# Feed-forward tiles split ahead of their scale chains, and a two-operation scaling on GpSimd

### What does this kernel compute?

```python
def bitlinear(x, w):                      # layer 0, feed-forward
    xn = layer_norm(x)
    x_hat = absmax_quant(xn)              # clip at +-128 of the row's largest value
    w_hat = ternarize_weights(w)          # sign(round(w / mean|w|)) * mean|w|
    return jnp.einsum('bsd,od->bso', x_hat, w_hat)
h = bitlinear(x, w_fc)                    # 512 -> 2048
h = jax.nn.gelu(h, approximate=False)
return bitlinear(h, w_proj)               # 2048 -> 512
...
scores = jnp.einsum('bhsr,bhlr->bhsl', q_r, k_r)   # layer 1, attention to the context
attn = jax.nn.softmax(scores, axis=-1)
ctx_c = jnp.einsum('bhsl,bld->bhsd', attn, kv_rope)
```

### What was edited?

VectorE's list: `hidden_low(0)` now stands ahead of `hidden_scales(0)`; `hidden_low(3)` and the split of the second folded query matrix stand ahead of `scales(3, 0, T - 1)`, and `normalise` ahead of `hidden_scales(3)`. TensorE's list: the transposes of hidden tile 2 stand behind `down0(1)` instead of behind its first 24 matmuls. GpSimd's list: the scaling of the probabilities has a second operation, a multiplication with 1.0.

```diff
@@ TensorE, down0
-                    if t == 1 and f == 12:
-                        hidden_transposed(2)
@@ TensorE
             down0(0)
             up0(3)
             down0(1)
+            hidden_transposed(2)
             fold_queries(0, 0)
             down0(2)
@@ VectorE
             hidden_means(1)
+            hidden_low(0)
             hidden_scales(0)
-            hidden_low(0)
             hidden_clipped(1)
@@ VectorE
             fold_low1(("w3", 0, 0))
-            scales(3, 0, T - 1, 1e-5)
             hidden_low(3)
             fold_low1(("w3", 0, 1))
+            scales(3, 0, T - 1, 1e-5)
+            normalise(nx, 0, T - 1)
             hidden_scales(3)
-            normalise(nx, 0, T - 1)
@@ GpSimd
                 for i in (0, 1):
-                    last = pool.tensor_scalar(pw[:, b % 4, i, :], pw[:, b % 4, i, :], mxs[:, u + 4 + i:u + 5 + i], None, ALU.mult)
+                    last = pool.tensor_scalar(pw[:, b % 4, i, :], pw[:, b % 4, i, :], mxs[:, u + 4 + i:u + 5 + i], 1.0, ALU.mult, ALU.mult)
```

### Where does the old version spend its time?

The page is one execution under the profiler, slowest core; times in us unless marked ns, Lnnn a source line. Parts: engine busy times, 40 slices in busy tenths (PEclk is TensorE's granted clock), DMA queues, the critical chain, the costliest instruction groups (busy, mean ns, idle before and its releaser), DMA issues.

```text
span 605.0 us, 7531 instructions
## 1 busy us (share of the span) xinstructions
PE 546.1 (90%) x2802; PEld 433.6 (72%) x2802; DVE 355.1 (59%) x725; ACT 270.0 (45%) x500; POOL 186.0 (31%) x182
## 2 busy tenths in 40 slices
PE   6789999899799999999999999858588999989997
PEld 3555666767588787789798787648566777767875
DVE  5487379788868974465564556771646434354410
ACT  4755313278926245553554544314135544654300
POOL 5500200311563023443243255606020242685000
PEclk9999999999799899999999999987899999999999
DMA  8430233070150301402120110301002432110000
GB/s 355 167 127 2 79 130 139 1 278 1 41 228 2 113 36 56 179 1 87 65 86 0 45 44 6 127 0 49 0 1 97 162 141 96 48 49 1 1 35 36
DMA packets 7380, 47.08 MB, mean 78 GB/s; under 512 B 816, under 2 KB 1072, under 8 KB 4272
## 3 DMA queue, kind: packets, MB, share of 16 engines
q1 hardware_dynamic: 7344, 46.59, 20.3%
HBM read 45.54 MB, written 1.05 MB: 77 GB/s over the span
## 4 chain that ended last, share of the span: by engine, by line
PE 63%; DVE 18%; ACT 11%; issue 4%; POOL 3%; DMA 1%; SPq 0%; DVEq 0%; ACTq 0%
PE bank L460 12%; PE bank L462 11%; PE bank L461 11%; PE bank L542 4%; PE bank L691 3%; DVE STG L1757 2%; PE bank L471 2%; PE bank L787 2%; PE bank L971 2%; PE bank L970 2%; PE bank L969 2%; PE bank L712 1%; PE bank L702 1%; PE bank L750 1%; POOL STG L1846 1%
## 5 line engine op out<-in xcount | busy, mean ns | idle before, releaser
L1878 POOL TENSOR_SCALAR PW<-PW,CONST 128x256 f32<-128x256 f32 x64 | 58.4, 924 | 96.3 <-DVE CONST L1668 87.1
L1817 POOL TENSOR_TENSOR RING<-STG,RING 128x512 fp32r<-128x512 f32 (+1 forms) x33 | 39.4, 1222 | 78.8 <-ACT RING L1254 78.8
L1317 DVE TENSOR_TENSOR PTW<-bank,PTW 128x512 fp32r<-128x512 f32 x32 | 22.1, 690 | 46.9 <-ACT PTW L1014 46.9
L1757 DVE TENSOR_TENSOR STG<-STG,bank 128x512 f32<-128x512 f32 x33 | 22.5, 682 | 36.2 <-ACT STG L1282 36.1
L1846 POOL TENSOR_SCALAR STG<-STG,CONST 128x512 f32<-128x512 f32 x24 | 19.1, 819 | 76.3 <-DVE CONST L1487 76.3
L1227 ACT ACTIVATE PW<-bank,CONST 128x256 f32<-128x256 f32 x32 | 15.2, 474 | 56.0 <-DVE CONST L1660 55.9
L691 PE MATMUL bank<-PJT,HT 128*128 128x512 f32 x128 | 34.7, 431 | 5.6 <-issue 4.2
L460 PE MATMUL bank<-XT,RING 128*128 128x512 f32 x88 | 35.3, 402 | 4.8 <-POOL RING L1817 2.9
L691 PEld LDWEIGHTS bank<-PJT,HT 128*128 128x128 f32 x128 | 26.6, 211 | 12.0 <-issue 6.1
L462 PE MATMUL bank<-XT,RING 128*128 128x512 f32 x88 | 34.3, 390 | 0.0
L461 PE MATMUL bank<-XT,RING 128*128 128x512 f32 x88 | 34.3, 390 | 0.0
(11 more groups left out here) (305 smaller groups left out, 1567.2 us busy)
## 6 DMA issues: line engine op xcount, KB each, us to landing
STG<-in_queries SPq DMA_DIRECT2D x4, 2176.0 KB, 8.4
STG<-in_mlp SPq DMA_DIRECT2D x11, 704.0 KB, 4.2
STG<-in_values SPq DMA_DIRECT2D x4, 1280.0 KB, 5.6
STG<-in_fc SPq DMA_DIRECT2D x4, 1024.0 KB, 5.9
STG<-in_pj SPq DMA_DIRECT2D x4, 1024.0 KB, 5.1
STG<-in_fold_qk SPq DMA_DIRECT2D x1, 2048.0 KB, 11.3
STG<-in_fold_vo SPq DMA_DIRECT2D x1, 2048.0 KB, 7.3
WDF<-in_wd SPq DMA_DIRECT2D x2, 1024.0 KB, 6.9
```

Of the source, the lines that this page charges most:

```text
L1317: dve.tensor_tensor(dst, psum(x)[:, :] if src is None else src, high.bitcast(F32), ALU.subtract).then_inc(*freed(x))
L1757: dve.tensor_tensor(hh[k % 2], sg[k % 2], bank[bank_of[x] + 1][:, :], ALU.mult).then_inc(*freed(x))
L1817: last = pool.tensor_tensor(dst[:, s], raw[:, s], high[:, s].bitcast(F32), ALU.subtract)
L1878: last = pool.tensor_scalar(pw[:, b % 4, i, :], pw[:, b % 4, i, :], mxs[:, u + 4 + i:u + 5 + i], None, ALU.mult)
```

### How fast was the old version?

| | before |
|---|---|
| median of three runs | 609.51 us |
| profiled execution | 607.12 us, its span 605.0 us |
| granted TensorE clock, mean | 0.974 |
| busy TensorE matmul | 546.1 us (90%) |
| busy VectorE | 355.1 us (59%) |
| busy ScalarE | 270.0 us (45%) |
| busy GpSimd | 186.0 us (31%) |

### What did the forecast say?

The prediction took TensorE as the busy engine where the change acts, twice standing still for late VectorE subtractions: 609.5 - 7 (feed-forward moves, of about 8) - 1.5 (GpSimd) = 601.0 us, range 597.0 to 605.0.

### What happened to the run time?

Change in run time: -1.7%.

The changed kernel takes 598.69 us (median of four runs, 597.97 to 600.15), the kernel before 609.63 us beside it (609.34 to 611.28). The ratio is 0.9834, with a 95% interval of 0.9803 to 0.9865: 10.9 us less. A second measurement gave 598.05 against 608.66 us, ratio 0.9829 (0.9790 to 0.9869). The profiled execution took 597.97 us, its span is 595.8 us.

What follows compares the result with a forecast made beforehand.

Steps and rivals of the forecast that it cites:

- The wait ahead of the first down block: First feed-forward layer, tile 0: with the subtractions first, the block starts near 158.3 instead of 161.84 us, 3.5 us gained.
- The speed of that block: First down block's 32 matmuls: up to 2.4 us more if it runs at 7.54 us instead of 9.99.
- The last tile: End of first feed-forward layer: next norm's scale chain, 2.3 us, and 1.33 us of idle move off TensorE's path.
- The limit by VectorE's other work: First feed-forward layer: VectorE's other chains become the limit for part, so 7 of about 8 us are counted.
- The transposes of tile 2: First feed-forward layer: moved behind the block, they hide the later wait for the clipped tile 2; no separate size given.
- The estimate of 450 ns: GpSimd's scaling of 256 columns: two operations should take about 450 ns instead of 924, judged by another line's 819 for 512.
- the rival: Attention loop: second operation costs GpSimd 59 us more, it paces at 3.7 us a step, some 614 us; slower 0.05.
- The gain was counted as 1.5 us: GpSimd's shorter scaling, mostly off the path: 1.5 us at the attention loop's start and in a few of its steps.

### Why was the prediction right?

The prediction was 601.0 us in a range of 597.0 to 605.0; the kernel took 598.69 us. The direction and the mechanism were right, and the gain was put 2.4 us too low by the medians.

**The main cause.** The change gains because TensorE no longer waits, in the first feed-forward layer, for a VectorE subtraction that stood behind scale operations nobody needed yet. With all the moves but GpSimd's line as before, the kernel took 600.78 us against 608.66, which is 7.9 of the 10.6 us that the whole change gained beside it (598.05 us). The stage from the last hidden products to the start of the attention shrank from 67.33 to 58.64 us: TensorE's idle time in it from 6.4 to 1.6 us, and its busy time, at the same work, from 60.89 to 57.06 us. One move carries most of it: with the subtractions of tile 0 alone put ahead of that tile's scale chain, the kernel took 599.64 us against 609.01, and the stage 60.10 us.

**The wait ahead of the first down block** was sized at 3.5 us. Measured from the start of the last hidden products, the block began after 6.32 us before and after 2.79 us with the change: 3.53 us. Right. In the kernel before, the profile puts the end of this idle time down to `issue`, that is, to no releaser that it shows; that VectorE's subtraction held the block is shown by the move of tile 0's subtractions alone, which gave the same 2.79 us. Part of the wait goes with GpSimd's work at that time, which the prediction didn't see. Timelines of TensorE, ScalarE, VectorE and GpSimd in the kernel before:

```profile
155.52 2.09 PE L661 MATMUL bank<-FCT,XT 128*128 128x512 f32 x8
...
156.92 0.56 ACT L1014 CAST HT<-bank 128x512 fp32r<-128x512 f32 x1
...
157.73 0.58 DVE L1340 SCALAR_TENSOR_TENSOR CONST<-CONST 128x1 f32<-128x1 f32 x1
...
159.02 0.63 DVE L1340 SCALAR_TENSOR_TENSOR CONST<-CONST 128x1 f32<-128x1 f32 x1
...
160.35 0.22 DVE L1340 SCALAR_TENSOR_TENSOR CONST<-CONST 128x1 f32<-128x1 f32 x1
...
148.62 11.69 POOL L1846 TENSOR_SCALAR STG<-STG,CONST 128x512 f32<-128x512 f32 x16 [25.07 <-DVE CONST L1487]
```

ScalarE's first copy was there at 157.48, so VectorE could have begun then. The one-column operations with two column operands took about 0.6 us each while GpSimd was rounding weights, up to 160.31, and 0.22 us right after. The chain lasted from 157.12 to 161.0, 3.9 us; in the changed kernel it runs from 160.25 to 162.4, behind GpSimd's work, in 2.2 us. No run took GpSimd's work away, so this part rests on the rows alone.

The Trainium skill, page "SBUF — State Buffer", section "Who interferes with whom", says that a VectorE instruction with two SBUF inputs contends with a GpSimd instruction that reads SBUF, and that whoever comes second waits. By that rule these one-column operations, which read two SBUF operands, should stretch beside GpSimd; the trace agrees, with 0.58 to 0.63 us against 0.22.

**The speed of that block** was said to return up to 2.4 us if the idle stretch had cost it. It took 7.54 instead of 9.99 us, 2.45 us less. The cause was shown by filling the idle time with 15 matmuls whose result is overwritten: the block then started no earlier, 6.31 us behind the start of the last hidden products, and took 7.59 us. The windows of the kernel before show the fall (us from and to, length, busy us and count of PE, PEld, DVE, ACT and POOL, granted clock, DMA share and GB/s):

```profile
157.00:160.00 3.00, 0.60 (x3) 0.18 (x1) 2.76 (x10) 3.00 (x7) 3.00 (x5) 1.00 0.00 0
160.00:161.00 1.00, 0.00 (x0) 0.00 (x0) 0.89 (x4) 1.00 (x1) 0.31 (x1) 0.62 0.00 0
161.00:166.00 5.00, 4.16 (x10) 3.32 (x11) 2.69 (x6) 5.00 (x5) 0.00 (x0) 0.50 0.37 101
166.00:167.00 1.00, 1.00 (x4) 0.81 (x3) 1.00 (x1) 0.93 (x2) 0.00 (x0) 0.50 0.89 383
167.00:172.00 5.00, 5.00 (x23) 4.05 (x23) 2.78 (x5) 0.00 (x0) 2.13 (x2) 0.99 0.99 417
```

TensorE did nothing from about 157.6 on; the granted clock went from its full level, 2.4 GHz, to the half, 1.2 GHz, between 160 and 161, and came back only about 167, some 5 us into the block.

**The last tile.** The prediction moved the chain of the next norm's scales, 2.3 us, and the 1.33 us of idle ahead of the last down block off TensorE's path. These are not two gains: of the 2.3 us that VectorE spent on the chain, only the 1.33 us showed as idle time on TensorE. VectorE's chain in the kernel before, its first and last operation, ahead of the subtractions at 206.67:

```profile
204.30 0.16 DVE L1362 TENSOR_SCALAR CONST<-CONST 128x3 f32<-128x3 f32 x1
...
206.47 0.16 DVE L1333 SCALAR_TENSOR_TENSOR CONST<-CONST 128x3 f32<-128x3 f32 x1
```

The idle did go. What the prediction did not name is the 1.6 us by which the last block's 24 matmuls became faster (7.34 to 5.71 us): the granted clock had fallen there too, to 0.52 at 208 us. This is the term that was left out: the stage was expected to gain about 7 of a possible 8 us and gained 8.6. With the last tile's edit alone the stage was 3.67 us shorter, 2.8 us of it behind the first block. But the last block ran as fast, 5.74 us, when only tile 0's subtractions were moved, with its 1.33 us of idle still ahead of it. Either edit brought this speed back, so their gains don't add: 7.23 and 3.67 us in the stage alone, 8.62 us in the whole change. The limit by VectorE's other work, for which the prediction kept back 1 of its 8 us, was real: the last product is added at 209.30 us, when VectorE is through with other subtractions, and TensorE then waits 0.20 and 0.55 us where it hadn't before.

**The transposes of tile 2.** The prediction moved them behind the second down block to hide a wait for the clipped tile. In the kernel before this wait was 0.87 us:

```profile
187.16 1.97 PE L671 MATMUL bank<-CONST,HB 128*128 128x128 f32 x16 [0.87 <-DVE HB L1518]
```

With tile 0's subtractions alone moved it was still 0.80 us; in the whole change no such wait is left. The move was not run alone.

**GpSimd.** The estimate of 450 ns for the new form was near the measured 482 ns, so the rival, a second operation that costs as much as the first, is excluded. That it came so near is partly luck: the 819 ns behind it are a mean of 24 operations from 684 to 1783 ns, with a median of 694. The rival also had GpSimd, at 3.7 us a step, pacing the whole loop, which the trace of the kernel before doesn't bear out: its 32 steps start 4.8 us apart on the mean, so 3.7 us would have set the pace only where steps follow each other more closely, down to 2.9 us.

The gain was counted as 1.5 us. By medians it was 2.25 us (the new scaling in the kernel before, 606.76 against 609.01) and 2.7 us (the whole change, 598.05, against the moves without it, 600.78). By the traces of the attention it was less. In some executions the granted clock falls there for about 4 us, which costs 1.7 us; with that fall the attention took 174.65 us with the new scaling and 175.63 to 175.70 with the old, without it 173.89 to 173.94 and 173.95 to 174.01. That is 1.0 us and about 0.1 us. GpSimd's saving of 28 us is off the path, as its idle time in front of the scaling shows (96.3 us before, 122.8 us after). In the trace of the whole change even the start given to TensorE, 0.8 us at the last transposes of probabilities, was mostly returned: its last wait in the attention became 2.18 us long instead of 1.40. First the row of the kernel before, then that of the changed one:

```profile
396.80 0.50 PE L460 MATMUL bank<-WO,CC 128*128 128x512 f32 x1 [1.40 <-DVE CC L1317]
...
387.98 0.50 PE L460 MATMUL bank<-WO,CC 128*128 128x512 f32 x1 [2.18 <-DVE CC L1316]
```

VectorE came late there, since its product of the lag matrices was stretched beside GpSimd's share of them, as its timeline after the change shows:

```profile
379.69 2.86 DVE L1651 TENSOR_TENSOR LAGL<-CONST,LAG 128x1024 fp32r<-128x1024 f32 x1
...
384.59 1.22 DVE L1651 TENSOR_TENSOR LAGL<-CONST,LAG 128x1024 fp32r<-128x1024 f32 x1
```

The first of these two equal operations took 2.86 us while GpSimd worked on its pair from 377.72 to 381.48. In the kernel before it took 1.92 us, also beside that pair, which then took 4.74 us instead of 3.76. With the new scaling alone, where that fall of the clock had delayed TensorE, it began as GpSimd's pair ended and took 1.36 us, and the last wait stayed at 1.40 us.

**How much of the number was luck.** In the pair of profiled executions the span shrank by 9.2 us, near the forecast 8.5, because two errors of opposite sign met: the stage of the feed-forward layer was counted 1.6 us too low, and the scaling at 1.5 us where the traces show 1.0 or less (another 0.4 us of the 9.2 lie behind the attention, where nothing was edited). The other 1.8 us of the 10.9 by medians are not placed in any stage.

**What stays open.** Why the medians give GpSimd's part over 2 us while the attention shows at most 1.0 at like clock. In the profiled executions of the moves without the new scaling and of the whole change, 1.7 us were that one fall of the granted clock in the attention, and the other differences lie in stages where the scaling doesn't run. Whether the shorter scaling makes the fall rarer (it is in one of three profiled executions with the new scaling and in three of five with the old) can't be told from so few traces.

### What carries over to other kernels?

An in-order engine that feeds TensorE should first issue what TensorE waits for, and only then the scalar chains whose results are needed at the end of the product; look in TensorE's timeline for idle time that ends with an operation queued behind tiny ones. Count such a wait by more than its length: the matmuls behind it show in their own durations whether the granted clock fell, here 9.99 us where the block takes 7.54 at full clock. Where several edits bring back the same clock, their gains don't add; run each alone before you count it. Saved work on an engine that idles before each of its operations is worth little: 28 us of GpSimd's work bought at most a tenth of that by the medians, and 1.0 us or less by the traces.

### What did the runs show of the hardware?

A product with one per-row scalar took GpSimd 924 ns for 128x256, and the same product followed by a product with 1.0 took 482 ns. One operation more was faster by nearly half; why, the traces don't show.

The last down block had the same 1.33 to 1.34 us of idle time before it in four kernels. In the kernel before and in the one with the new scaling alone it ran in part at a lowered clock (7.34 us for 24 matmuls in both); in the two kernels in which only the first block had been helped, some 43 us earlier, by moving tile 0's subtractions or by filling the idle time, it ran at full speed (5.74 and 5.70 us). So the idle time right before a block doesn't settle its clock alone. The windows of the kernel before around this block:

```profile
206.00:208.00 2.00, 0.67 (x4) 0.51 (x4) 1.86 (x7) 0.58 (x1) 0.00 (x0) 1.00 0.67 139
208.00:209.00 1.00, 1.00 (x4) 0.76 (x4) 1.00 (x2) 0.00 (x0) 0.00 (x0) 0.52 0.63 261
209.00:213.00 4.00, 4.00 (x14) 3.17 (x13) 3.65 (x16) 0.00 (x0) 0.00 (x0) 0.69 0.95 409
```

The clock was granted in full through the idle time and fell about 208, when the block was already running (it had started at 207.50). In the attention's last output product after the change, matmuls of 512 columns started 0.24 us apart before the granted clock fell from about full (0.97 from 388.0 to 388.8) to 0.50 (from 388.8 to 390.0), and 0.43 us apart behind that:

```profile
388.55 0.44 PE L462 MATMUL bank<-WO,CC 128*128 128x512 f32 x1
388.79 0.63 PE L460 MATMUL bank<-WO,CC 128*128 128x512 f32 x1
389.22 0.63 PE L461 MATMUL bank<-WO,CC 128*128 128x512 f32 x1
```

The Trainium skill, page "TensorE: Matmul & The Clock Gate", section "Wait — 56ns, not 53.3ns?", gives 426.7 ns from start to start for 512 columns at 1.2 GHz and 215.7 ns at 2.4 GHz. The trace agrees at the lower level (0.43 us) and is somewhat above it at the full one (0.24 us).
